# A graph network layer with experts: the scatter-adds go to the output tensor itself

## The diff under test

The output tensor `out_dram` gets 3200 + 7168 rows in place of 3125, and the tensor `acc` is gone. The nodes' rows are stored to the output tensor in the combine stage, and the experts' rows are added to it by the scatter-adds. The two DMAs from `acc` to the output and the wait for them are taken out. The host returns the first 3125 rows.

```diff
@@ phase_combine
             def rows_out(c):
                 sp.wait_ge(s_res, (c + 1) * CT_)
-                sp.dma_start(d["acc"][c * CT_ * P:(c + 1) * CT_ * P, :].rearrange("(t p) c -> p t c", p=P), chunk(X, c)).then_inc(s_xt, 16)
+                sp.dma_start(d["out"][c * CT_ * P:(c + 1) * CT_ * P, :].rearrange("(t p) c -> p t c", p=P), chunk(X, c)).then_inc(s_xt, 16)
@@ phase_experts
         def _(sp):
             for u in range(UE):
                 sp.wait_ge(s_sc[u], 16 * HB * NI)
-            whole = N // 16 * 16
-            sp.dma_start(d["out"][0:whole, :].rearrange("(a b) c -> a (b c)", b=13), d["acc"][0:whole, :].rearrange("(a b) c -> a (b c)", b=13)).then_inc(s_out, 16)
-            sp.dma_start(d["out"][whole:N, :], d["acc"][whole:N, :]).then_inc(s_out, 16)
-            sp.wait_ge(s_out, 32)
...
                 pool.nop(nofuse=True)
-                pool.indirect_dma_start(d["acc"], bass.IndirectOffsetOnAxis(ap=T["DX"][:, u, 0:1], axis=0), YG[:, u * C:(u + 1) * C], None,
+                pool.indirect_dma_start(d["out"], bass.IndirectOffsetOnAxis(ap=T["DX"][:, u, 0:1], axis=0), YG[:, u * C:(u + 1) * C], None,
                                         compute_op=ALU.add).then_inc(s_sc[u], 16)
@@ build
-    d["acc"] = nc.dram_tensor("acc", (NT * P + NSLOT, C), F32).ap()
@@ kernel
-    d["out"] = nc.dram_tensor("out_dram", (N, C), F32, kind="ExternalOutput").ap()
+    d["out"] = nc.dram_tensor("out_dram", (NT * P + NSLOT, C), F32, kind="ExternalOutput").ap()
     build(nc, d)
     r = _run(nc, [{f"in_{n}_dram": a[n] for n in DRAM_IN}], core_ids=[0])
-    return r.results[0]["out_dram"]
+    return r.results[0]["out_dram"][0:N]
```

More of the change, by code:

```diff
@@ L1502, in phase_experts @@
     s_sc = [sem(f"ex_scattered{u}") for u in range(UE)]
-    s_gi, s_di, s_t, s_xt, s_wc, s_h, s_hg, s_y, s_yb, s_ye, s_out = (sem("ex_" + n) for n in
-        ("gather_indices", "scatter_indices", "turned", "turned_copied", "weights_copied", "hidden", "activated", "rows", "rows_biased", "rows_weighted",
-         "rows_out"))
+    s_gi, s_di, s_t, s_xt, s_wc, s_h, s_hg, s_y, s_yb, s_ye = (sem("ex_" + n) for n in
+        ("gather_indices", "scatter_indices", "turned", "turned_copied", "weights_copied", "hidden", "activated", "rows", "rows_biased", "rows_weighted"))
     NI = NTILE // UE
```

## The program it belongs to

```python
edge_index = jnp.stack([src, dst])
xn = _layernorm(x, axis=-1)
x = x + _L0_gnn_ref(xn, edge_index, edge_type_64, ...)       + _L0_mix_ref(xn[None], ...)[0]      # x: 3125 nodes x 256, float32
x = x + _L0_ffn_ref(_layernorm(x, axis=-1)[None], ...)[0]
return x

# _L0_ffn_ref: 8 experts, two of them per node
logits = xf @ gate_w + gate_b
probs = jax.nn.softmax(logits, axis=-1)
top2_vals, top2_idx = jax.lax.top_k(probs, 2)
cw = jnp.zeros((N, Ee), dtype=xf.dtype).at[jnp.arange(N)[:, None], top2_idx].add(top2_vals)
# for each expert
h = jax.nn.gelu(xf @ w1 + bb1, approximate=False)            # 256 -> 512
y = h @ w2 + bb2                                             # 512 -> 256
acc = acc + we[:, None] * y
```

## Baseline

| | |
|---|---|
| median of 3 runs | 1226.24 us |
| profiled execution, own time | 1227.94 us |
| profiled execution, span | 1226.2 us |
| mean granted TensorE clock | 0.944 |
| busy: PE, PEld, DVE, ACT, POOL | 1093.1, 840.7, 902.7, 814.5, 814.4 us |
| HBM read, written | 188.00 MB, 34.25 MB |

### One profiled run, no edit

One profiled execution on the slowest core, in us unless ns is written; L12 is line 12 of the kernel. 1 busy time (PEld: TensorE's weight loads), 2 busy tenths in 40 slices (PEclk: granted clock), 3 DMA queues, 4 the chain that ended last, 5 costly groups with the idle time before them and its releaser, 6 DMA issues. The chain is left out here.

```text
span 1226.2 us, 26602 instructions
## 1 busy us (share of the span) xinstructions
PE 1093.1 (89%) x7190; PEld 840.7 (69%) x7191; DVE 902.7 (74%) x1987; ACT 814.5 (66%) x2874; POOL 814.4 (66%) x875
## 2 busy tenths in 40 slices
PE   4999956899999999999999999998993799999992
PEld 3677744567667667766676666767982788888872
DVE  5688557999999999999999999977886522332320
ACT  3344400588888898888888898834773656666661
POOL 4676657777777777777777777507871456666662
PEclk9999965799999999999999999999995899999996
DMA  8333448888888888888888888676227533443344
GB/s 239 114 126 120 144 116 251 240 242 240 241 240 238 245 236 238 242 244 238 240 243 237 240 235 244 196 238 216 87 82 227 152 61 62 65 62 63 64 64 122
DMA packets 130429, 220.53 MB, mean 180 GB/s; under 512 B 24773, under 2 KB 89453, under 8 KB 129993
## 3 DMA queue, kind: packets, MB, share of 16 engines
q0 software_dynamic: 48832, 138.49, 41.8%
q1 hardware_dynamic: 81480, 80.63, 21.5%
HBM read 188.00 MB, written 34.25 MB: 181 GB/s over the span
## 5 line engine op out<-in xcount | busy, mean ns | idle before, releaser
L661 POOL DMA_INDIRECT KV<-kv,ixs x464 | 476.6, 1027 | 150.1 <-issue 115.8
L677 ACT ACTIVATE KV<-KV,WS 128x65 f32<-128x65 f32 x1728 | 434.0, 336 | 18.0 <-ACT RR L723 14.8
L790 PE MATMUL ps_o<-KV,PM 128*128 128x260 f32 x928 | 253.6, 396 | 21.2 <-DVE PM L909 14.9
L771 PE MATMUL ps_qe<-Q,PT 128*128 x1392 | 202.2, 285 | 5.6 <-DVE PT L877 4.8
L790 PEld LDWEIGHTS ps_o<-KV,PM 128*128 128x128 f32 x928 | 159.3, 191 | 61.2 <-DVE PM L909 30.2
L771 PEld LDWEIGHTS ps_qe<-Q,PT 128*128 128x128 bf16 x1392 | 137.3, 100 | 53.1 <-issue 9.9
L795 PE MATMUL ps_o<-ACC,ident 128*128 x464 | 157.8, 422 | 0.6 <-ACT ACC L703 0.6
L898 DVE TENSOR_TENSOR KV<-KV,ps_qe 128x512 f32<-128x512 f32 x232 | 149.7, 676 | 0.2
L891 DVE TENSOR_TENSOR KV<-KV,ps_u 128x1024 f32<-128x1024 f32 x116 | 140.2, 1209 | 8.5 <-DMA KV<-kv,ixs 8.5
L1560 POOL DMA_INDIRECT acc<-YG,DX x56 | 89.2, 1592 | 78.4 <-issue 46.6
L904 DVE TENSOR_REDUCE S<-KV 128x16 f32<-128x1024 f32 x116 | 138.8, 1197 | 1.1
(11 more groups left out here) (293 smaller groups left out, 1635.8 us busy)
## 6 DMA issues: line engine op xcount, KB each, us to landing
dlb<-dl_rows SPq DMA_DIRECT2D x116, 128.0 KB
tyb<-ty_rows SPq DMA_DIRECT2D x116, 64.0 KB
KV<-kv,ixs POOLq DMA_INDIRECT x464
kv<-kvb SPq DMA_DIRECT2D x25, 258.0 KB, 2.6
xs_rows<-xs SPq DMA_DIRECT2D x25, 256.0 KB, 2.7
KV<-xs_rows SPq DMA_DIRECT2D x10, 640.0 KB, 9.7
Q<-in_f_W_dram SPq DMA_DIRECT2D x8, 512.0 KB, 6.8
KV<-in_f_W_dram SPq DMA_DIRECT2D x8, 512.0 KB, 6.3
```

Of the source, the lines that this page charges most:

```text
L661: pool.indirect_dma_start(kv[:, c % KR, n, :], None, d["kv"], bass.IndirectOffsetOnAxis(ap=T["ixs"][:, c % KR, n:n + 1], axis=0)).then_inc ...
L677: m = a.activation(part, part, ACT.Copy, scale=W[:, c % 2, s * H + h:s * H + h + 1])
L771: m = pe.matmul(T["ps_qe"][:, p % 3, k, :], T["PT"][:, h, (p % 2 * 2 + k) * P:(p % 2 * 2 + k + 1) * P], T["Q3"][:, bass.ds(at + n * C, C)] ...
L790: m = pe.matmul(T["ps_o"][:, p % RO, 0:A], PM[:, p // 2 % 2, p % 2 * 2 + k, :], kv[:, c % KR, 2 * x + k, C:KVW], start=(k == 0), stop=False)
```

## Measured

About level: a run takes 0.43% less time than it did.

The kernel after takes 1221.54 us, the median of 5 runs (1218.68 to 1223.23), beside 1226.58 us for the kernel before in the same comparison. The ratio is 0.9957 with a 95% interval of 0.9942 to 0.9971: 5.3 us less (3.6 to 7.1), where the forecast was 12 us less and the range ended at 1217.5 us. In a second comparison the same kernel gave a ratio of 0.9954 (0.9937 to 0.9970).

The account below looks back on a forecast made before the run. The prediction took the acc-to-out copy behind the last scatter-add to bound the end: 12.5 us less 0.4 us of closing work leaves 12.1 us, and 1226.24 - 12.1 = 1214.1 us. It forecast 1214.3 us, range 1212.0 to 1217.5 us.

Parts of the forecast that it names:

- What bounds the end before: End of the span: single scatter-adds, the last landing about 1213.7 us, then only the copy from acc to out until 1226.2 us.
- About 0.4 us of closing work is left: After the later copy lands at about 1225.8 us: some 0.4 us, needed after the last scatter-add as well.
- hide nothing that would come back elsewhere: Behind the last landing: the 12.5 us without GpSimd, ScalarE and VectorE work cover nothing, so 12.1 us are gained.
- No other engine is busy at all: From SyncE's start of the copy at 1213.74 us to 1226.2 us, only the copy was said to run.
- The rival that would have made it slower: Experts' stage: 56 scatter-adds to the output, each 0.25 us later, cost 14 us, about 1228 us; chance of slower 0.02.

## Afterwards

### Why the prediction was wrong

The forecast was 1214.3 us (its sum, 1226.24 - 12.1, gives 1214.1), and 1221.54 us was measured. The main cause: the copy of the output did not run alone. GpSimd's drain at the end of the block, an instruction of its queue that the closing barrier waits for, is 6.27 us long in both kernels, with every scatter-add landed. It ran under the copy, and when the copy was gone the drain set the end. From the last scatter-add's landing to the end of the span it was 12.5 us before and 6.8 us after; the change took away only the part of the copy that stuck out behind the drain, 5.7 us.

- **What bounds the end before: right.** The copy began when the last scatter-add had landed, and SyncE waited 10.8 us for it. The stage ahead of it ran as before: TensorE was busy 76.3 of 80 us in its middle, and the last scatter-adds were 4.5 to 4.7 us apart in both.
- **"About 0.4 us of closing work is left", and nothing is hidden under the copy: the step that failed.** The prediction took the whole 12.5 us behind the last landing as the copy's, less 0.4 us, and held that they "hide nothing that would come back elsewhere". The 0.4 us were taken as the end of the span minus the copy's landing. That is what is left when the longest item has ended, not what the other items need once it is taken out. The closing work behind the last scatter-add was 6.8 us. The sum with the right term is 12.5 - 6.8 = 5.7 us, so about 1220.5 us, against the measured 5.3 us (3.6 to 7.1). With GpSimd's drain left out as well, the time was 1213.64 us, 10.8 us less than the kernel before beside it (8.8 to 12.7), and only 0.5 us passed from the landing to the end: that is the kernel that the forecast described.
- **"No other engine is busy at all": true of the table by windows, and misread.** The table by windows counts no sequencer instructions, and a drain is one. The instructions on the block's own line do show it. Before the change, the drain's row at 1213.9 us with 6272 ns gives an end at 1220.2 us, 5.6 us ahead of the copy's: the size of the result stood there. With the drain removed from the kernel before, whose copy covers it, the time did not move (ratio 1.0005, 0.9992 to 1.0018). With only 5 of the 3125 rows copied, SyncE was ready 2.2 us after the last landing and the end still came 6.8 us after it.
- **The rival that would have made it slower, scatter-adds that land later in the launch's output: did not happen.** With everything kept in the kernel's own tensor and the copies left out, the ratio was 0.9951 (0.9933 to 0.9969), that of the changed kernel, and the median landing of the 56 scatter-adds came 3.7 us after the issue, beside 3.8 us in the kernel before and in the changed kernel.
- **The spread of single executions is real but not the cause.** Leaving out the drain moved the ratio from 0.9954 to 0.9912, with intervals that do not touch (0.9937 to 0.9970 and 0.9896 to 0.9928). In the first pair of profiles the changed kernel's last landing came 1.0 us later, behind a combine stage that was 1.4 us longer at a granted clock of 0.87 instead of 0.89. In a second profile of the same kernel it came at 1213.8 us, as before the change, and the drain was 6.27 us again.

The Trainium skill, Perfetto Trace Analysis, section "DMA Instruction — SWDGE (GPSIMD)", says that the profile's end of an indirect DMA on GpSimd is the end of making its descriptors, not of moving data. The trace agrees: the last scatter-add's row lasts 1.55 us, and SyncE saw its landing 3.8 us after its start. The Trainium skill, Perfetto Trace Analysis, section "Sequencer-only Instruction (DRAIN, etc)", says that such an instruction is shown from when its semaphores are satisfied to when it has executed, so the 6.27 us do not hold the wait for the last landing. The trace agrees here too: the drain begins at 1214.94 us, behind the wait that was released at 1214.7 us.

The fastest of these kernels adds the drain's removal to the change. With both it ran at 0.9912 of the kernel before (0.9896 to 0.9928), beside 0.9954 to 0.9957 for the change alone. It keeps GpSimd's and SyncE's waits for all scatter-adds.

### What to carry to other kernels

When the last item of a program is taken out, the end falls to the next one that was running under it: list what each engine's sequencer still does after the common starting point, drains above all, and subtract only down to the longest of those. A window without busy engines is not an empty window, and a wait put down to an engine that has long been done points at something unnamed. If GpSimd has issued indirect DMAs and all of them are waited for by semaphore anyway, look at the drain that closes its block; where it is on the path, closing the block without it can be worth about as much again as the change itself (0.9912 with both against 0.9954 here, with the waits for all scatter-adds kept). Whether it may be left out for good is not shown by these runs.

### What the runs showed of the hardware

In this stage GpSimd's drain grows with the indirect DMAs issued since the drain before it. With all of them landed it took 0.04 us behind none, 0.38 us behind 4, 5.94 us behind 108 and 6.27 us behind 112; (6.27 - 0.38) / 108 is about 0.055 us for each, as a mean, since nothing between 4 and 108 was run (the 4 between 108 and 112 make 0.08 us each). In these runs the time and GpSimd's other instructions since the last drain grew along with the number of DMAs, but they are not the price: the drain that closes the combine stage of the kernel before, 123.5 us after the drain before it and behind 127 other instructions of GpSimd and its queue, ended 0.1 us after GpSimd's last instruction, and that of the route stage 0.07 us after it. Neither stage issues an indirect DMA. Two drains one behind the other cost no more than one. When the drain was allowed to start before the last landing it lasted 8.54 us and ended 1.9 us earlier, counted from that landing. Drains spread over the stage made the closing one short, but each took about 4 us, with its wait for what was in flight, and the kernel took 20 us more than before.

What stays open is what the 0.055 us are spent on, and how it goes with other patterns. The edges' stage issues 464 indirect DMAs ahead of its drain, for which that price would give 25 us. The drain there started before the last three or four of them had, lasted 10.5 to 12.0 us from profile to profile, and in the kernel before ended 3.7 us after their data had stopped moving (796.3 and 792.6 us). So the 0.055 us do not carry over to that stage. Its drain ran under work that lasted 33 us longer, and no run here varied it. Nor was anything run on whether the drain is needed for a reason that these launches do not show.
